# Loads, squares, lists and gathers in another order in a routed feed-forward kernel

**Profiler page.** How to read it: one execution, slowest core, us unless ns; L and a number is a source line. 1 busy time by engine, 2 the same in 40 slices (tenths; PEclk the granted TensorE clock), 3 DMA queues, 4 the chain that set the end, 5 groups by cost and what they waited for, 6 DMA issues and landing times.

```text
span 310.6 us, 9891 instructions
## 1 busy us (share of the span) xinstructions
PE 282.0 (91%) x3577; PEld 255.4 (82%) x3578; DVE 200.9 (65%) x367; ACT 147.9 (48%) x230; POOL 192.2 (62%) x158
## 2 busy tenths in 40 slices
PE   7899999947899999999999999999999999999830
PEld 5576689835899999999999999999999999999720
DVE  3858867825686686786777768778687554565510
ACT  3568760006265565655645655556554443433310
POOL 6024443271028878878878878878788888886231
PEclk9979999675999999999999999999999999999995
DMA  5999999975002322423324223232332332433121
GB/s 160 311 410 416 420 426 417 422 281 178 0 19 39 55 53 38 68 36 47 57 34 60 44 38 64 35 52 53 43 57 37 51 56 38 63 41 51 19 32 18
DMA packets 15423, 36.81 MB, mean 119 GB/s; under 512 B 4034, under 2 KB 10402, under 8 KB 13186
## 3 DMA queue, kind: packets, MB, share of 16 engines
q0 software_dynamic: 9376, 12.49, 23.6%
q1 hardware_dynamic: 5170, 23.83, 19.7%
q10 hardware_dynamic: 848, 0.13, 0.2%
HBM read 29.17 MB, written 9.50 MB: 125 GB/s over the span
## 4 chain that ended last, share of the span: by engine, by line
PE 76%; DVE 9%; DMA 4%; issue 4%; ACT 3%; SPq 1%; POOL 0%; DVEq 0%; ACTq 0%; POOLq 0%
PE banks L802 34%; PE bank L818 32%; PE bank L782 3%; DVE store L878 2%; DMA xs_region<-xn_dram,gather_idx 2%; ACT cond_region L521 2%; PE bank L690 1%; DVE store L854 1%; DMA out_rows<-row_region,scatter_idx 1%; DMA cond_region<-in_c_w 1%; PE banks L682 1%; DVE cond_region L1021 1%; PE banks L664 1%; ACT row_region L528 1%; PE bank L672 1%
## 5 line engine op out<-in xcount | busy, mean ns | idle before, releaser
L802 PE MATMUL banks<-xs_region,store 128*128 128x128 f16 x1872 | 111.9, 219 | 0.8 <-issue 0.2
L818 PE MATMUL bank<-store 128*128 x936 | 108.6, 273 | 2.7 <-DVE row_region L1098 1.6
L480 POOL DMA_INDIRECT out_rows<-row_region,scatter_idx x39 | 95.3, 2444 | 24.7 <-issue 14.5
L802 PEld LDWEIGHTS banks<-xs_region,store 128*128 x1872 | 107.9, 98 | 2.8 <-issue 1.7
L818 PEld LDWEIGHTS bank<-store 128*128 128x128 f16 x936 | 89.6, 98 | 13.4 <-issue 3.2
L1087 DVE SCALAR_TENSOR_TENSOR row_region<-banks,undo_up,b1s_sb 128x1024 f32<-128x1024 f32 x39 | 50.1, 1284 | 50.2 <-PE banks L802 50.2
L468 POOL DMA_INDIRECT xs_region<-xn_dram,gather_idx x39 | 38.6, 991 | 38.2 <-ACT row_region L591 27.1
L583 ACT ACTIVATE store<-row_region 128x1024 f16<-128x1024 f32 x39 | 41.2, 1057 | 30.9 <-DVE row_region L1087 30.9
L1092 DVE SCALAR_TENSOR_TENSOR store<-row_region,store 128x1024 f16<-128x1024 f32 x39 | 47.7, 1223 | 11.2 <-ACT store L583 11.2
L577 ACT COPY xs_region<-bank 128x512 f16<-128x512 f16 x39 | 22.8, 586 | 51.1 <-PE bank L782 51.1
L473 POOL DMA_INDIRECT xs_region<-gates_dram,gather_idx x39 | 37.9, 972 | 12.3 <-issue 12.3
(11 more groups left out here) (151 smaller groups left out, 183.8 us busy)
## 6 DMA issues: line engine op xcount, KB each, us to landing
store<-in_w SPq DMA_DIRECT2D x16, 1024.0 KB, 21.3
store<-in_x SPq DMA_DIRECT2D x8, 256.0 KB, 4.7
xn_dram<-xs_region POOLq DMA_DIRECT2D x8, 256.0 KB, 6.8
cond_region<-in_c_w SPq DMA_DIRECT2D x8, 192.5 KB, 7.0
cond_region<-in_b SPq DMA_DIRECT2D x1, 1024.0 KB
xs_region<-xn_dram,gather_idx POOLq DMA_INDIRECT x39
xs_region<-gates_dram,gather_idx POOLq DMA_INDIRECT x39
out_rows<-row_region,scatter_idx POOLq DMA_INDIRECT x39
```

The source lines that it names most:

```text
L480: pool.indirect_dma_start(out=out, out_offset=bass.IndirectOffsetOnAxis(ap=scatter_idx[:, t:t + 1], axis=0), in_=y_sb[:, t % 2], in_offset ...
L802: mm = pe.matmul(ps_h[slot][:, c], weights(pair[w], w, column(c, k), P), xgt[:, slot, a, k], start=j == 0, stop=j == len(terms) - 1)
L818: mm = pe.matmul(ps_y[slot], ht[:, slot, a, c], weights(pair[w], w, W1N + c * D, D), start=c == 0 and a == HI and w == HIGH_AT, stop=c == ...
```

**Timings so far.**

| what | before |
|---|---|
| median of 3 executions, us | 313.7 (309.02 to 314.1) |
| the profiled execution, us | 312.31 |
| its span, us | 310.6 |
| TensorE busy | 282.0 us (91%) |
| VectorE busy | 200.9 us (65%) |
| ScalarE busy | 147.9 us (48%) |
| GpSimd busy | 192.2 us (62%) |
| scatters (L480), 39 | 95.3 us, 2444 ns each |
| row gathers (L468), 39 | 38.6 us, 991 ns each |
| gate gathers (L473), 39 | 37.9 us, 972 ns each |
| HBM read / written, MB | 29.17 / 9.50 |

**Reference program.**

```python
# cond, per batch b with w1, w2, b1, b2, gamma, beta of its language
h = relu(x @ w1 + b1)
xn = layernorm(x + h @ w2 + b2) * gamma + beta
# routed experts, over all 2048 rows
logits = xn @ W_router + b_router
top_vals, top_idx = top_k(logits, 2)
weights = softmax over the two kept logits
for e in range(8):                       # 256 -> 1024 -> 256
    y = relu(xn @ W1[e] + b1[e]) @ W2[e] + b2[e]
    out += y * weights[:, e] where e was chosen
return x + out
```

**Modification.** On the queue of SyncE the loads of all languages' numbers and rows go to ScalarE's queue, and one half of the first expert's weights is loaded two batches earlier, the next three at most two batches earlier. TensorE gets ten idle products in one stage, and counts the members before the products of experts 2 and 3 instead of after three of them. VectorE reduces the first squares ahead of the counts, writes `gather_idx` earlier in the lists' chain, and forms the sum and reciprocal of the gates after the scales. GpSimd gathers the first four tiles' rows before it multiplies the gates, and ScalarE stores the gates after its first two weight pieces. The number of the high region of the first rank becomes a constant. Among the tiles each scatter goes ahead of the two gathers.

```diff
@@ -308,6 +308,7 @@
         grown_ready = sem("grown_ready")
         member_ready = sem("member_ready")
         kept_ready = sem("kept_ready")
+        den_sum = sem("den_sum")
         den_ready = sem("den_ready")
         gates_ready = sem("gates_ready")
         gates_stored = sem("gates_stored")
@@ -387,16 +388,14 @@
                 sp.dma_start(raw[:, e, cols], w12[e, :, cols]).then_inc(raw_in[w][e], 16)
 
             sp.dma_start(lang_sb[:], lang).then_inc(lang_in, 16)
-            load_rows(0)
-            sp.dma_start(lang_all[:], lang.broadcast_to([CR, B])).then_inc(lang_all_in, 16)
-            sp.dma_start(c_rows_sb[0:CR], c_rows).then_inc(c_rows_in, 16)
-            load_rows(1)
+            for b in range(2):
+                load_rows(b)
             sp.wait_ge(lang_in, 16)
             for b in range(B):
                 load_adapter(b)
                 if b + 2 < B:
                     load_rows(b + 2)
-                for e, w in {2: ((0, 0),), 3: ((0, 1),), 5: ((1, 0), (1, 1))}.get(b, ()):
+                for e, w in {0: ((0, 0),), 2: ((0, 1),), 3: ((1, 0),), 5: ((1, 1),)}.get(b, ()):
                     load_weights(e, w)
             for e in range(2, E):
                 for w in range(2):
@@ -461,8 +460,6 @@
             pool.wait_ge(grown_ready, 1)
             pool.wait_ge(member_ready, 1)
             pool.tensor_tensor(diff, grown, member[:, 0:NT], ALU.mult).then_inc(kept_ready, 1)
-            pool.wait_ge(den_ready, 1)
-            pool.tensor_tensor(gates, diff, per_expert(rden), ALU.mult).then_inc(gates_ready, 1)
 
             def gather(t):
                 pool.indirect_dma_start(
@@ -485,6 +482,8 @@
             pool.wait_ge(gather_ready, 1)
             for t in range(RING):
                 gather(t)
+            pool.wait_ge(den_ready, 1)
+            pool.tensor_tensor(gates, diff, per_expert(rden), ALU.mult).then_inc(gates_ready, 1)
             pool.wait_ge(gates_stored, 16)
             for t in range(RING):
                 gather_gates(t)
@@ -492,10 +491,10 @@
             pool.wait_ge(out_init, 32)
             for t in range(TILES):
                 pool.wait_ge(y_ready, t + 1)
+                scatter(t)
                 if t + RING < TILES:
                     gather(t + RING)
                     gather_gates(t + RING)
-                scatter(t)
             for slot in range(2):
                 pool.wait_ge(y_added[slot], (TILES + 1 - slot) // 2 * 16)
 
@@ -538,6 +537,8 @@
                 act.wait_ge(xn_ready, b + 1)
                 act.copy(xs[:, b, :, HI], x_sb[:, b]).then_inc(rows_high, 1)
 
+            act.dma_start(lang_all[:], lang.broadcast_to([CR, B])).then_inc(lang_all_in, 16)
+            act.dma_start(c_rows_sb[0:CR], c_rows).then_inc(c_rows_in, 16)
             act.dma_start(norm_sb[:], norm_all).then_inc(bound_in, 16)
             act.dma_start(b1_sb[:], b1_t).then_inc(bound_in, 16)
             act.dma_start(wr_sb[:], w_router.rearrange("(k p) e -> p k e", p=P)).then_inc(router_in, 16)
@@ -556,9 +557,6 @@
             act.activation(scratch[:], eps[:], ACT.Exp)
             act.wait_ge(diff_ready, 1)
             act.activation(grown, diff, ACT.Exp).then_inc(grown_ready, 1)
-            act.wait_ge(gates_ready, 1)
-            act.dma_start(gates_dram.rearrange("(p t) e -> p t e", p=P), gates).then_inc(gates_stored, 16)
-
             regions = {}
 
             def weights_high(n):
@@ -592,11 +590,13 @@
                                scale=gate_of[:, t % RING, bass.ds(e, 1)]).then_inc(y_ready, 1)
 
             act.wait_ge(listed_ready, 1)
-            regions[0] = number(act, RANK_LOW, 0), number(act, RANK_HIGH, 0)
+            regions[0] = number(act, RANK_LOW, 0), E
             rows_copy(0)
             act.wait_ge(scale_ready, 1)
             weights_high(0)
             weights_high(1)
+            act.wait_ge(gates_ready, 1)
+            act.dma_start(gates_dram.rearrange("(p t) e -> p t e", p=P), gates).then_inc(gates_stored, 16)
             rows_copy(1)
             weights_high(2)
             weights_high(3)
@@ -696,7 +696,10 @@
                     keep_warm(8, 2)
                 if j == 0:
                     pe.wait_ge(terms_ready, 1)
-                stages(j, (adapted, 0), (gamma, 0), (norm_rows_t, 1), (beta, 0), (adapter_hidden, -1))
+                stages(j, (adapted, 0), (gamma, 0))
+                if j == 1:
+                    keep_warm(10, 6)
+                stages(j, (norm_rows_t, 1), (beta, 0), (adapter_hidden, -1))
                 if j == -1:
                     pe.wait_ge(consts, 2)
                     pe.wait_ge(bounds_sq, 1)
@@ -715,10 +718,6 @@
             gram(1, 0)
             route(B - 1)
             gram(1, 1)
-            pe.wait_ge(xt_ready, B)
-            for e, w in ((2, 0), (2, 1), (3, 0)):
-                gram(e, w)
-
             pe.wait_ge(consts, CONSTS)
             pe.wait_ge(member_ready, 1)
             pe.matmul(ps_cum, before[:], member[:], start=True, stop=False)
@@ -726,7 +725,8 @@
                 mm = pe.matmul(ps_cum[:, t + 1:], ones_h[:], member[:, t].unsqueeze(1).broadcast_to([P, NT - t, E]),
                                start=False, stop=t == NT - 1)
             mm.then_inc(count_mm, 1)
-            for e, w in ((3, 1), (4, 0), (4, 1), (5, 0), (5, 1)):
+            pe.wait_ge(xt_ready, B)
+            for e, w in ((2, 0), (2, 1), (3, 0), (3, 1), (4, 0), (4, 1), (5, 0), (5, 1)):
                 gram(e, w)
 
             for c in range(TOP):
@@ -993,6 +993,7 @@
             def wide(v):
                 return v.unsqueeze(1).broadcast_to([P, E, E])
 
+            norm_bound(0)
             dve.wait_ge(count_mm, 1)
             then(dve.tensor_scalar(padded, ps_cum[:, NT], (P - 1) / 2, TO_TILES, ALU.add, ALU.add))
             then(dve.tensor_scalar(tiled, padded, -TO_TILES, None, ALU.add))
@@ -1025,27 +1026,21 @@
             for c in range(TOP):
                 for g in range(2):
                     one_hots(c, g)
-            dve.wait_ge(kept_ready, 1)
-            dve.tensor_reduce(den, diff, AX_X, ALU.add)
             then(dve.tensor_scalar(passed, tend, tile_start[:], None, ALU.is_le))
-            dve.reciprocal(rden, den).then_inc(den_ready, 1)
             then(dve.tensor_reduce(rank_at, passed, AX_X, ALU.add))
             dve.tensor_scalar(keys[:, 0:1], rank_at, E - 1.0, None, ALU.min)
             then(dve.tensor_scalar(keys[:, 1:2], rank_at, E - 1.0, -1.0, ALU.min, ALU.add))
+            dve.wait_ge(table_mm, 1)
+            dve.tensor_scalar(gather_idx[:], ps_tab, -1.0, 0.0, ALU.add, ALU.max).then_inc(gather_ready, 1)
             then(dve.tensor_tensor(same, rank[:].unsqueeze(1).broadcast_to([P, 4, E + 1]),
                                    keys[:].unsqueeze(2).broadcast_to([P, 4, E + 1]), ALU.is_equal))
             then(dve.tensor_tensor(same_id, same, ids[:].unsqueeze(1).broadcast_to([P, 4, E + 1]), ALU.mult))
             then(dve.tensor_reduce(found, same_id, AX_X, ALU.add))
             dve.tensor_copy(found_h, found).then_inc(found_ready, 1)
-            dve.wait_ge(table_mm, 1)
-            dve.tensor_scalar(gather_idx[:], ps_tab, -1.0, 0.0, ALU.add, ALU.max).then_inc(gather_ready, 1)
             then(dve.tensor_scalar(empty, ps_tab, 0.0, spare[:], ALU.is_equal, ALU.mult))
             dve.scalar_tensor_tensor(scatter_idx[:], ps_tab, -1.0, empty, ALU.add, ALU.add).then_inc(scatter_ready, 1)
             dve.wait_ge(found_mm, 1)
             dve.tensor_copy(listed[:], ps_found).then_inc(listed_ready, 1)
-            norm_bound(0)
-            dve.wait_ge(listed_ready, 1)
-            regions = {0: (number(dve, RANK_LOW, 0), number(dve, RANK_HIGH, 0))}
             for g in range(1, len(GRAMS_DONE)):
                 norm_bound(g)
             dve.wait_ge(sq_mm, 1)
@@ -1057,6 +1052,12 @@
             scale_then(dve.tensor_scalar(bound[:], ps_sq[:, 0:E, 0], sq_all[:, 0:1], sq_all[:, 1:2], ALU.mult, ALU.add))
             dve.tensor_scalar(undo[:, 0:E], biased_u[:, 0:E], 23, None, ALU.logical_shift_left)
             scale_then(power(bound[:], half_exp_h[:], biased_h[:], scale_h[:]))
+            dve.wait_ge(kept_ready, 1)
+            dve.tensor_reduce(den, diff, AX_X, ALU.add).then_inc(den_sum, 1)
+            dve.wait_ge(den_sum, 1)
+            dve.reciprocal(rden, den).then_inc(den_ready, 1)
+            dve.wait_ge(listed_ready, 1)
+            regions = {0: (number(dve, RANK_LOW, 0), E)}
 
             def undo_factors():
 
```

**Estimate beforehand.** The prediction took TensorE to bound the kernel from 92 us on, and the weight loads the path before. Savings of 2.0 us at the start and 2.7 at the end sum to 4.7, giving 309.0 us, 8 times in 10 between 304.8 and 313.0.

**Effect.** New time over old: 1.0236, so slower.

| what | before | after |
|---|---|---|
| median, us (10 executions each) | 313.9 | 320.2 |
| ratio to before, 95% interval | 1 | 1.0236 [1.0146, 1.0326] |
| span of the profiled execution, us | 310.6 | 318.0 |
| first product up (L802) starts | 77.6 | 75.9 |
| from there to TensorE's end | 220.7 | 233.5 |

The change makes the kernel slower by 2.4%. The last three rows split the two spans: the start is 1.7 us shorter and the tail 3.6 us, but the 39 tiles take 12.7 us more. Executions of one kernel differ by some per cent, and the ratios here leave out those more than 1.5% above the fastest, so a ratio can differ from that of the two medians.

What follows compares the result with a forecast made beforehand.

Steps and rivals of the forecast that it cites:

- The step that failed: Among the tiles: GpSimd repeats the same five and a half microseconds in either order, so the rate stays.
- The rival I gave: Among the tiles: scatters land after the next row is ready, GpSimd delays TensorE 0.3 us a tile; some 321 us; slower by over 2%: 0.06.
- The tail: After the last tiles: the last scatter starts near 301.6 instead of 304.30 us, 2.7 us less.
- The start: Ahead of the tiles, on the weight loads' path: one 1 MB load put ahead fills an early DMA hole, 2.0 us less.
- Counting ahead of three products: Ahead of the tiles: starts the lists some 2 us sooner, off the path that the loads end.
- The idle products: Ahead of the tiles, on TensorE: lift a 0.66 clock at 15 to 20 us, off the path that the loads end.
- The gate sums: Ahead of the tiles, behind the scales: add about 0.6 us to VectorE but meet its 1.88 us wait, so 0.

**Why the prediction was wrong.**

I forecast 309.0 us, faster than the 313.7 us of the kernel before; the changed kernel took 320.2 us. **The step that failed** was the sentence that among the tiles GpSimd repeats the same five and a half microseconds in either order, so the rate stays. GpSimd's own cycle did stay within a tile's time, but the order moves the row gather and the scatter against the moments at which TensorE needs rows and hands over its products, and I had not put a number on the slack there. The stretch of the tiles, which I took to stay the same, grew by 12.7 us.

**The main cause** is the scatter placed ahead of the gathers. With that one edit made alone to the kernel before, it took 318.0 us (ratio 1.0194 [1.0091, 1.0298]); with all of the change but that edit, 311.7 us (1.0042 [0.9989, 1.0095]). The stretch of the tiles grew from 220.7 to 233.5 us with the change and was 219.9 us with the order put back.

- **Late rows.** The gather started 0.26 us after a tile's row was ready and started 2.19 us after it once the scatter's 1.61 us stood in between; TensorE wants the rows 5.5 to 6.3 us after the ready row, and the gather takes about 2.9 us to land, 3.4 to 4.6 us in the tiles where it was slow. TensorE waited 5.7 us for rows in 6 tiles between 88 and 305 us. With the rows gathered one tile earlier and the scatter still first the kernel took 312.7 us (1.0019 [0.9963, 1.0075]), so this is the larger part of the loss by the times; in that kernel's trace, of a longer execution, half of the 12.7 us is gone.
- **A late hand-over.** In that kernel no rows were late, and 14 tiles still began their epilogue about 1.2 us late, while GpSimd wrote descriptors; the tiles took 227.4 us. The changed kernel has 11 such tiles, the kernel before none from the third on. In nine of the 14 a scatter had begun 0.4 us ahead of the end of the product up, but four tiles with the same 0.4 us were on time. With the gates' gather also put ahead of the scatter, the scatter lies behind that end, and 20 tiles in a row took 111.9 us against 114.5; the first half of that kernel's tiles had late hand-overs all the same. So that descriptor writing delays the hand-over is argued, and not shown.
- **The rival I gave** (each scatter lands after the next row is ready, GpSimd holds TensorE back, some 321 us) has nearly the right time by another way: scatters waited for scatters 0.8 us in all between 88 and 305 us. GpSimd's cycle did not bound the tiles, its order did. That the number fits is luck.
- **The tail**, forecast at 2.7 us less, was right in mechanism and small in size: 12.2 to 8.6 us, 3.6 us less. (I had the last scatters of the kernel before 4.65 us or more apart; two of them are 4.52 us apart.)
- **The start**, forecast at 2.0 us less because the loads end sooner: the last half of the weights did land sooner (62.4 us instead of 64.1), and the first product up came 1.7 us sooner. But the path did not end on the loads any more: TensorE's last product of weights ran 3.8 us after its half had landed. In the five kernels with the changed start the first product up came 12.5 to 13.0 us after the gather numbers, whether these came at 59.4 or at 64.8 us, so the start followed the lists, which I had off the path. In each of the five the last reduction of squares began 0.9 to 1.3 us after GpSimd had written the fourth row gather, though its product had ended 2.3 to 2.8 us before; that the first causes the second is not shown. Nor is the 1.7 us shown as a gain: the kernel with the old start and only the scatter moved had its first product up at 76.2 us, between the 75.9 and the 77.6. The rest of the change without the scatter order showed no gain in time.
- **Counting ahead of three products**, which I took to start the lists 2 us sooner and off the path, had the opposite sign. TensorE stood 2.50 us for VectorE's members and then did all eight products ahead of the table, so the gather numbers came at 63.1 instead of 59.4 us. With the count put back behind the three products (and the gathers first) the kernel took 307.5 us (0.9884 [0.9798, 0.9970]), 4.2 us under the same kernel with the count ahead. Of this the traces give 1.2 us to the place of the count at a granted clock of 1.00; in the changed kernel the clock was 0.50 (1.2 GHz) from 50 to 55 us, which made it 3.6 us. The rest of the 4.2 us is not explained.
- **The idle products**, which I took to lift the clock of 0.66 from 15 to 20 us: it was 1.00 there in the changed kernel, but 0.69 in a kernel with the same idle products and 1.00 in one without them. No run shows that they lift it.
- **The gate sums** moved behind the scales cost nothing, as forecast: VectorE still waited 0.93 us for ScalarE ahead of its first weight piece.

**What to carry to other kernels.**

A loop that a queueing engine repeats at the same rate can still break the loop that it feeds: for each operation that changes place, take from the trace the time from its trigger to its consumer, and subtract its landing time. Where a consumer has 1 to 2 us of slack and a 1.6 us operation moves ahead of it, put it behind, or feed the consumer one buffer earlier. And where an in-order engine is moved up to a wait for another engine, the independent work that used to fill that wait comes behind it.

**What the runs showed of the hardware.**

- A scatter's descriptors took 1.62 us when VectorE's epilogue was elsewhere and 2.64 us when they started 0.08 us into its 1.23 us operation with two SBUF inputs (137.82 against 137.74 us). The Trainium skill, "SBUF — State Buffer", section "SBUF: two separate sides", says that such an operation and a GpSimd operation that reads SBUF exclude each other on a shared pair of ports for the whole instruction; the trace agrees, with 1.02 us more.
- TensorE's hand-over came late in some tiles while GpSimd wrote descriptors: a scatter begun at 141.00 us, a product up that ended at about 141.4 us, and both waiting engines starting at 142.62 and 142.71 us, when the scatter ended. In the same kernel a scatter begun at 269.83 us, as far ahead of such an end, left VectorE on time at 270.41 us. The Trainium skill, "SBUF — State Buffer", section "SBUF: two separate sides", says that TensorE never waits for another engine at SBUF's engine ports; if so, this lateness has another cause, which no run here isolates.
- Four of the traced kernels are alike up to the tiles, and in all four TensorE stood 2.50 us ahead of the count. Their granted clock from 50 to 55 us was 0.50, 0.72, 1.00 and 1.00; it was 1.00 in the kernel that filled that gap with products. The first product up came at 75.9, 77.4, 75.3 and 72.9 us, and at 72.4 us with the gap filled. The same code got both clocks, so a clock read from one trace is not yet an effect of the code.
